# Both norms of the rows between two attentions from one set of statistics

**Profiler page.** One profiled execution on the slowest core, in us unless ns is written; L12 is line 12 of the kernel. 1 busy time (PEld: TensorE's weight loads), 2 busy tenths in 40 slices (PEclk: granted clock), 3 DMA queues, 4 the chain that ended last, 5 costly groups with the idle time before them and its releaser, 6 DMA issues. The chain is left out here.

```text
span 1035.5 us, 17421 instructions; the slowest of 8 cores (1021.3 to 1035.5 us)
## 1 busy us (share of the span) xinstructions
PE 904.2 (87%) x6540; PEld 616.2 (60%) x6540; DVE 683.4 (66%) x1426; ACT 561.6 (54%) x1200; POOL 199.1 (19%) x126
## 2 busy tenths in 40 slices
PE   4088799999999999999998487869999999679997
PEld 3056456545555544545423466656777777579997
DVE  3367587789889998899400567685656555366775
ACT  2115445655676676677766245664544444446664
POOL 3415014101100000000000145770200000134442
PEclk9679699899999998999969688999999999789999
DMA  5725322500160000000000222104000000435500
GB/s 146 177 68 126 58 66 64 93 17 17 43 117 17 17 10 8 2 1 1 2 1 27 106 78 81 46 1 170 22 1 1 2 1 2 200 121 214 208 7 11
DMA packets 23748, 60.78 MB, mean 59 GB/s; under 512 B 4976, under 2 KB 6640, under 8 KB 22640
## 3 DMA queue, kind: packets, MB, share of 16 engines
q1 hardware_dynamic: 23664, 59.67, 19.8%
HBM read 50.21 MB, written 8.65 MB: 57 GB/s over the span
## 5 line engine op out<-in xcount | busy, mean ns | idle before, releaser
L827 DVE TENSOR_REDUCE mx_a<-ring_aa 128x1 f32<-128x512 f32 (+2 forms) x576 | 337.9, 651 | 67.5 <-PE ring_aa L596 36.5
L755 ACT ACTIVATE p_a<-ps_aa 128x512 f32<-128x512 f32 (+3 forms) x640 | 294.2, 540 | 157.6 <-PE ps_aa L682 80.4
L642 PE MATMUL ring_aa<-K_a,Q_a 48*128 48x512 f32 (+2 forms) x640 | 206.1, 446 | 37.2 <-DMA Q_a<-qk_a 34.7
L682 PE MATMUL ps_aa<-Q_a,K_a 50*128 50x512 f32 (+2 forms) x640 | 224.8, 460 | 5.2 <-ACT p_a L755 2.4
L682 PEld LDWEIGHTS ps_aa<-Q_a,K_a 50*128 50x128 f32 x640 | 101.8, 193 | 99.3 <-ACT p_a L755 74.6
L701 PE MATMUL po_aa<-p_a,spare 128*17 128x512 f32 (+3 forms) x1280 | 150.0, 571 | 0.0
L642 PEld LDWEIGHTS ring_aa<-K_a,Q_a 48*128 48x128 f32 x640 | 103.2, 196 | 70.3 <-DMA Q_a<-qk_a 35.1
L1534 PEld LDWEIGHTS b_po<-V_b,b_pT 128*128 128x128 f32 x576 | 73.3, 191 | 34.8 <-issue 33.4
L1499 PE MATMUL b_ps<-K_b,O_then_Q 128*128 128x512 f32 (+1 forms) x160 | 76.2, 562 | 8.1 <-PEq L1112 8.1
L1534 PE MATMUL b_po<-V_b,b_pT 128*128 128x128 f32 x576 | 78.2, 276 | 3.9 <-DVE b_o L1655 3.8
L1628 DVE TENSOR_REDUCE b_mx<-b_ps 128x1 f32<-128x512 f32 (+1 forms) x80 | 50.9, 636 | 42.2 <-PE b_ps L1499 25.7
(11 more groups left out here) (213 smaller groups left out, 1624.4 us busy)
## 6 DMA issues: line engine op xcount, KB each, us to landing
e_w<-in_w_experts SPq DMA_DIRECT2D x5, 2688.0 KB, 9.6
spare<-in_w_experts SPq DMA_DIRECT2D x3, 2688.0 KB, 9.3
qk_a<-fr_r_hi SPq DMA_DIRECT2D x16, 256.0 KB, 2.8
qk_a<-fr_r_lo SPq DMA_DIRECT2D x16, 256.0 KB, 3.1
K_a<-qk_a SPq DMA_DIRECT2D x32, 128.0 KB, 6.1
Q_a<-qk_a SPq DMA_DIRECT2D x32, 128.0 KB, 4.2
O_then_Q<-in_x SPq DMA_DIRECT2D x4, 512.0 KB, 11.0
K_a<-qk_a SPq DMA_DIRECT2D x32, 64.0 KB, 5.8
```

The source lines that it names most:

```text
L642: return nc.tensor.matmul(bank[:, out:out + wide], Q[s, n % NQR, st, t * P:(t + 1) * P], K[s, 2 * g + st, c * CH:c * CH + wide], start=Tru ...
L682: last = nc.tensor.matmul(bank[:, s0:CH], K[s, 2 * g + st, kt * P:(kt + 1) * P], Q[s, n % NQR, st, s0:CH], start=True, stop=not diagonal, ...
L755: nc.scalar.activation(p[:, u % NPU, h, c0:CH], ps[:, b % NSB, c0:CH], ACT.Exp, scale=SCALE_A).then_inc(exped, 1)
L827: nc.vector.tensor_reduce(top, scores, axis=AX.X, op=ALU.max).then_inc(free(step), 1)
```

**Starting point.**

- median of 3 executions: 1035.23 us (1031.35 to 1087.6)
- the profiled execution, its own time: 1037.27 us
- its span, slowest core (core 2): 1035.5 us
- spans of the 8 cores: 1021.3 to 1035.5 us
- mean granted TensorE clock, core 2: 0.918
- busy: TensorE, VectorE, ScalarE, GpSimd: 87%, 66%, 54%, 19%
- TensorE busy in 580-600, 600-620, 620-640 us: 9.86, 16.27, 13.07 us of 20
- VectorE busy in the same: 14.47, 12.87, 14.74 us
- granted clock in the same: 0.66, 0.83, 0.76

**Reference program.**

```python
x = x + _layernorm(_L0_attn_ref(_layernorm(x), w_qkv, w_o))
x = x + _layernorm(_L0_ffn_ref(_layernorm(x), ln_w, ff_ln_w, wq, wk, wv, wo, gate_w, w1, w3, w2))

def _layernorm(x, axis=-1, eps=1e-05):
    m = jnp.mean(x, axis=axis, keepdims=True)
    v = jnp.var(x, axis=axis, keepdims=True)
    return (x - m) / jnp.sqrt(v + eps)

def _L0_ffn_ref(x, ...):          # x is R here
    residual = x
    h = rmsnorm(x, ln_w)          # x * rsqrt(mean(x * x) + 1e-05) * ln_w
    q, k, v = h @ wq, h @ wk, h @ wv
    ...                           # rotation, causal softmax, o
    x = o @ wo + residual
    residual = x
    h = rmsnorm(x, ff_ln_w)
    ...                           # 8 experts, the best 2 of each row
    return out + residual
```

**Patch.** For each block, only the statistics of x are taken besides those of the projection. ScalarE's second root is now that of (1 + 1e-05) * variance + 1e-10, which covers both norms at once, and the normed rows are made from x by one scale and one offset, both kept in two buffers. R is not made for the whole block; own rows of x are stored, and R is made from them once, on VectorE, in the query section. The rows of x of block c+2 are loaded once block c has been normed, since they take its buffer. In the expert stage the two roots are taken as a power of -1/2 on GpSimd, which leaves out ScalarE's root and VectorE's reciprocal.

```diff
     moments(nc, chain, core, tiles, src)
+    chain.link(nc.vector.tensor_scalar(core.rstd[:, 0:tiles, :], core.mv[:, 0:tiles, 1:2], EPS, None, ALU.add))
     chain.eng.wait_ge(rooted, answer)
-    chain.link(nc.vector.reciprocal(core.rstd[:, 0:tiles, :], core.rstd[:, 0:tiles, :]))
...
     mean, ms = core.mv[:, 0:tiles, 0:1], core.rstd[:, 0:tiles, :]
     chain.link(nc.vector.tensor_tensor(ms, mean, mean, ALU.mult))
-    chain.link(nc.vector.tensor_tensor(ms, ms, core.mv[:, 0:tiles, 1:2], ALU.add))
+    chain.link(nc.vector.scalar_tensor_tensor(ms, ms, EPS, core.mv[:, 0:tiles, 1:2], ALU.add, ALU.add))
     chain.eng.wait_ge(rooted, answer)
-    chain.link(nc.vector.reciprocal(ms, ms))
 LN_LINKS, LN_AT = 3, 2
-RMS_LINKS, RMS_AT = 5, 4
+RMS_LINKS = 4
...
                 nc.vector.memset(core.eps[:], EPS).then_inc(set_up, 1)
+                nc.vector.memset(core.eps2[:], EPS * EPS)
+                nc.vector.memset(core.minus_half[:], -0.5)
                 nc.vector.memset(po[:], 0.0).then_inc(po_cleared, 1)
...
-    LINKS = LN_LINKS + 2 + LN_LINKS + RMS_LINKS
-    ROOT_AT = (LN_AT, LN_LINKS + 2 + LN_AT, 2 * LN_LINKS + 2 + RMS_AT)
-    SCALE_AT, ADDED_AT = ROOT_AT[2] + 1, LN_LINKS + 2
+    LINKS = LN_LINKS + 2 + LN_LINKS + 1
+    ROOT_AT = (LN_AT, LN_LINKS + 2 + LN_AT)
+    ADDED_AT = LN_LINKS + 2
     def __init__(self, core, O_all, x_in, wo_in):
         self.core, self.nc, self.O_all, self.x_in, self.wo_in = core, core.nc, O_all, x_in, wo_in
-        rows = core.spare[:, 0:4 * TPC * D].rearrange("p (n t d) -> p n t d", n=4, t=TPC)
-        self.x, self.R, self.xn = rows[:, 0:2, :, :], rows[:, 2, :, :], rows[:, 3, :, :]
+        rows = core.spare[:, 0:3 * TPC * D].rearrange("p (n t d) -> p n t d", n=3, t=TPC)
+        self.x, self.xn = rows[:, 0:2, :, :], rows[:, 2, :, :]
         self.shift = core.shift
         self.x_loaded = [core.sem(f"or_x_loaded{i}") for i in range(2)]
         self.wo_loaded, self.wo_high, self.wo_low = (core.sem(f"or_{n}") for n in ("wo_loaded", "wo_high", "wo_low"))
         self.turned = core.sem("or_turned")
         self.hi, self.lo, self.y_done = (core.sem(f"or_{n}") for n in ("hi", "lo", "y_done"))
-        self.chained, self.rooted, self.R_done = (core.sem(f"or_{n}") for n in ("chained", "rooted", "R_done"))
+        self.chained, self.rooted = core.sem("or_chained"), core.sem("or_rooted")
...
     def root(self, act, c, k):
         core = self.core
-        src = core.rstd[:] if k == 2 else core.mv[:, :, 1:2]
         act.wait_ge(self.chained, c * self.LINKS + self.ROOT_AT[k])
         if k == 0:
-            wait(act, self.scaled, c)
-        self.nc.scalar.activation(core.rstd[:], src, ACT.Sqrt, bias=core.eps[:]).then_inc(self.rooted, 1)
+            ins = self.nc.scalar.activation(core.rstd[:], core.mv[:, :, 1:2], ACT.Sqrt, bias=core.eps[:])
+        else:
+            ins = self.nc.scalar.activation(core.rstd[:], core.mv[:, :, 1:2], ACT.Sqrt, bias=core.eps2[:], scale=1.0 + EPS)
+        ins.then_inc(self.rooted, 1)
...
     def norms(self, dve, chain, c, py):
-        nc, core, shift, R = self.nc, self.core, self.shift, self.R
+        nc, core, shift = self.nc, self.core, self.shift
+        scale, offset = core.scales[:, c % 2, 0, :, :], core.scales[:, c % 2, 1, :, :]
         xc = lambda t: self.x[:, c % 2, t, :]
         y = lambda t: py[:, t // 2, (t % 2) * D:(t % 2 + 1) * D]
-        def reciprocal_root(k):
-            dve.wait_ge(self.rooted, 3 * c + k + 1)
-            chain.link(nc.vector.reciprocal(core.rstd[:], core.rstd[:]))
         dve.wait_ge(self.y_done, c + 1)
         moments(nc, chain, core, TPC, y)
         yield
-        reciprocal_root(0)
+        dve.wait_ge(self.rooted, 2 * c + 1)
+        chain.link(nc.vector.reciprocal(core.rstd[:], core.rstd[:]))
...
         moments(nc, chain, core, TPC, xc)
         yield
-        reciprocal_root(1)
-        wait(dve, self.own_stored, c * 2 * TPC * 16)
-        for t in range(TPC):
-            last = nc.vector.tensor_scalar(R[:, t, :], xc(t), core.mv[:, t, 0:1], core.rstd[:, t, :], ALU.subtract, ALU.mult)
-        last.then_inc(self.R_done, 1)
-        dve.wait_ge(self.R_done, c + 1)
-        moments(nc, chain, core, TPC, lambda t: R[:, t, :])
-        mean, ms = core.mv[:, :, 0:1], core.rstd[:]
-        chain.link(nc.vector.tensor_tensor(ms, mean, mean, ALU.mult))
-        chain.link(nc.vector.tensor_tensor(ms, ms, core.mv[:, :, 1:2], ALU.add))
-        yield
-        reciprocal_root(2)
+        dve.wait_ge(self.rooted, 2 * c + 2)
+        wait(dve, self.scaled, c - 1)
+        chain.link(nc.vector.reciprocal(scale, core.rstd[:]))
+        chain.link(nc.vector.scalar_tensor_tensor(offset, core.mv[:, :, 0:1], -1.0, scale, ALU.mult, ALU.mult))
         assert chain.n == (c + 1) * self.LINKS, chain.n
         yield
+    def residual_root(self, act):
+        core = self.core
+        act.wait_ge(self.chained, NC * self.LINKS + LN_AT)
+        self.nc.scalar.activation(core.rstd[:, 0:OT, :], core.mv[:, 0:OT, 1:2], ACT.Sqrt, bias=core.eps[:]).then_inc(self.rooted, 1)
+    def residual(self, dve, chain):
+        nc, core = self.nc, self.core
+        dve.wait_ge(self.own_stored, NC * TPC * 16)
+        moments(nc, chain, core, OT, lambda t: core.X[:, t, :])
+        dve.wait_ge(self.rooted, 2 * NC + 1)
+        chain.link(nc.vector.reciprocal(core.rstd[:, 0:OT, :], core.rstd[:, 0:OT, :]))
+        for t in range(OT):
+            last = nc.vector.tensor_scalar(core.R[:, t, :], core.X[:, t, :], core.mv[:, t, 0:1], core.rstd[:, t, :], ALU.subtract, ALU.mult)
+        chain.link(last)
...
                 for c in range(NC):
-                    sp.wait_ge(out_rows.R_done, c + 1)
                     sp.wait_ge(x_done, c + 1)
                     for t in range(TPC):
                         b = c * TPC + t
                         r0 = (b * OWN_B) % P
-                        for dst, src in ((core.X, x_out[0:OWN_B, t, :]), (core.R, R[0:OWN_B, t, :])):
-                            sp.dma_start(dst[r0:r0 + OWN_B, b * OWN_B // P, :], src).then_inc(own_stored, 16)
+                        sp.dma_start(core.X[r0:r0 + OWN_B, b * OWN_B // P, :], x_out[0:OWN_B, t, :]).then_inc(own_stored, 16)
                     if c == NC - 3:
                         for dst, src, loaded in for_queries:
                             sp.dma_start(dst, src).then_inc(loaded, 16)
                     if c + 2 < NC:
+                        sp.wait_ge(normed, c + 1)
                         out_rows.load_x(sp, c + 2)
...
                 for tab, src in ((cos, cos_q_in), (sin, sin_q_in)):
                     sp.dma_start(tab[:, NC % 2, :], src.rearrange("p a b -> p (a b)")).then_inc(tab_loaded[NC % 2], 16)
-                sp.wait_ge(own_stored, NC * 2 * TPC * 16)
+                sp.wait_ge(own_stored, NC * TPC * 16)
...
                 def norm_h(c):
-                    act.wait_ge(chained, c * LINKS + SCALE_AT)
+                    act.wait_ge(chained, (c + 1) * LINKS)
                     wait(act, h_turned, c)
                     for t in range(TPC):
-                        last = nc.scalar.activation(xn[:, t, :], R[:, t, :], ACT.Copy, scale=core.rstd[:, t, :])
+                        last = nc.scalar.activation(xn[:, t, :], x[:, c % 2, t, :], ACT.Identity, bias=scales[:, c % 2, 1, t, :],
+                                                    scale=scales[:, c % 2, 0, t, :])
                     last.then_inc(normed, 1)
...
                 out_rows.root(act, 0, 0)
                 out_rows.root(act, 0, 1)
-                out_rows.root(act, 0, 2)
+                norm_h(0)
                 act.wait_ge(w_loaded, 16)
...
                     if c + 2 < NC:
                         out_rows.high_part(act, c + 2, tr)
-                    if c + 1 < NC:
-                        out_rows.root(act, c + 1, 2)
                     if c + 1 < NC:
...
                     if n < 2:
                         high_queries(2 + n)
+                    if n == 3:
+                        out_rows.residual_root(act)
             @block.gpsimd
             def _(pool):
                 def shift_x(c):
                     pool.wait_ge(chained, c * LINKS + ADDED_AT)
-                    wait(pool, own_stored, c * 2 * TPC * 16)
+                    wait(pool, own_stored, c * TPC * 16)
                     nc.gpsimd.tensor_tensor(x_out[:], x[:, c % 2, :, :], out_rows.shift[:].broadcast_to([P, TPC, D]), ALU.add).then_inc(x_done, 1)
-                pool.wait_ge(chained, SCALE_AT)
-                nc.gpsimd.tensor_tensor(xn, R, core.rstd[:].broadcast_to([P, TPC, D]), ALU.mult).then_inc(normed, 1)
+                shift_x(0)
                 low_weights(pool, 1)
-                shift_x(0)
                 for c in range(NC):
...
                 steps = out_rows.first_steps(dve, py)
                 out_rows.low_part(dve, 1, tr)
-                for _ in range(4):
-                    next(steps)
+                next(steps)
+                next(steps)
```

(23 more changed lines are left out.)

**Predicted.** Between the attentions TensorE was taken to wait on VectorE's order of work. Gains of 16.3 us, less 2.5 for the residual, plus 0.5 in the expert stage, gave 14.3 us off 1035.2: 1021 us, range 1011 to 1031.

**Effect.** Change in run time: -1.0%.

The changed kernel took 1027.49 us (median of 20 executions, 1017.95 to 1074.13); the kernel before took 1035.38 us (median of 20, 1026.2 to 1112.84). The ratio is 0.9899, 95% interval 0.9872 to 0.9926: about 10.5 us of 1035 less (7.7 to 13.2). Medians hold executions in which the cores of one die had a lower granted clock; the ratios here leave those out.

A forecast was written before the change was run, and what follows sets the result against it.

The forecast's parts named there:

- the cosine products behind the R work: Between the attentions, VectorE makes R (3.41 us) and its statistics before multiplying the next projection by the cosines, so TensorE waits.
- scale and offset would be ready sooner: In each block, the norm's scale and offset were to be ready two small operations after the second root.
- The waits listed: TensorE's largest waits between the attentions, given as 7.5, 7.0, 5.8 and 3.1 us.
- The waits in the blocks: Between the attentions, 4.0 us of 7.5, 6.0 of 7.0 and all of 3.1 us of TensorE's waits were to go.
- the projection's waits: TensorE's 7.5 us wait, of which 4.0 us were counted, as the other half has the chain before the removed part.
- the cosine products': TensorE's 7.0 us of waits between the attentions, of which 6.0 us were counted as gained.
- the low parts': TensorE's 3.1 us wait between the attentions, all of which was counted as gained.
- The head: Start of the middle stage: about 6 us of work goes, a ScalarE norm of about 1.7 comes; 3.2 of 5.8 us gained.
- The residual: Query section: the residual for own rows returns on VectorE, which runs without a gap there, costing about 2.5 us.
- The expert stage: The 1.28 us table load leaves the path: 0.5 us gained at the first root, nothing at the last.

**Why the prediction held as a sum, and where its terms were off.**

The forecast was 1021 us, 1011 to 1031, by 14.3 us off 1035.2. Measured were 1027.5 us as a median and a ratio of 0.9899 (0.9872 to 0.9926), which is 10.5 us. The direction and the range held; of the mechanism, the forecast named the right work, but only the smaller part of the way in which it costs time. The main cause of the gain is that VectorE no longer makes R and its statistics for every block: with that work put back for three of the four blocks, the kernel took 1.0016 of the time of the kernel before.

**Main cause: the work was right, its path only in part.** It was said that VectorE's second set of statistics and R set TensorE's waits between the attentions. Put back on VectorE for blocks 1 to 3 of the changed kernel, ahead of the norm's offset, this work made the middle stage 122.8 us for 106.4 (120.1 before), and the whole took 1.0016 (0.9976 to 1.0056) of the kernel before: nothing of the gain was left. Put back behind the offset, it made the stage 113.5 us. So of the 16.3 us that the work costs there, 9.2 come from a norm that is ready later, on which ScalarE's swaps and TensorE's transposes wait, and 7.1 from VectorE's time. The forecast had named the cosine products behind the R work as the link. That is the smaller part, the 7.1: with the work behind the offset the second cosine product of a block came right after it, and TensorE waited 6.2 us for cosine products instead of 2.4 (core 0). That scale and offset would be ready sooner it also said, but not which wait this would shorten, and this is the larger part. Part of the order alone gives nothing: with the first cosine product of blocks 1 and 2 put ahead of the R work and nothing removed, the stage was 123.2 us, 3.1 longer than before. The kernel with the work put back ahead keeps that order too, which is why the work costs more there than the 13.7 us that the stage gained.

**The waits listed: two were left out.** The forecast called 7.5, 7.0, 5.8 and 3.1 us the largest waits of TensorE in the stage. The same view has one of 8.1 us, at the end of the stage for the last rotated query sums, and one of 6.3 us in the head. The second stayed at 6.3 us. The first grew to 10.0 us, since the residual is made ahead of those sums.

**The waits in the blocks: the term was near by its total, wrong in its parts.** It took 4.0 us from the projection's waits, 6.0 from the cosine products' and 3.1 from the low parts', 13.1 in all; the three blocks became 14.2 us shorter. The projection gave 5.6. Of the cosine products' 7.0 us only 5.1 lie within the blocks, and they became 2.4; the other 1.9 come later and stayed. The low parts' wait grew from 3.1 to 4.5, since TensorE came earlier to a chain of ScalarE and VectorE that was no shorter. So TensorE's time without work fell by 7.6 us on the two cores compared (15.7 to 8.2), and its busy time for nearly the same matmuls by 6.6 (52.7 to 46.1), with the granted clock from 0.85, 0.79 and 0.91 to 0.92, 1.00 and 1.00; by the medians of the 8 cores it is 9.5 and 4.7 us. The sum had no term for the second. How much of it made the blocks shorter stays open: with the work put back behind the offset, the third block took 17.1 to 17.2 us both where TensorE was busy for 10.1 us at a granted clock of 1.00 and where it was busy for 12.7 us at 0.80, the slower matmuls filling what was a wait, while in the kernel before a difference of 2.3 us went with 1.0 us of length. That 13.1 came near 14.2 is in part luck.

**The head: half of what was counted.** 3.2 of 5.8 us were counted; it became 1.5 us shorter (17.0 and 15.6 us; TensorE's first key product 18.6 and 17.1 us after the start). The transposes' wait of 5.8 us fell to 1.8, but a new one of 2.2 us for the low part of the normed rows came in. ScalarE now makes the norm (2.08 us, about 1.7 counted) ahead of the high parts of the weights, so these begin only 1.7 us earlier (10.2 for 11.9 us after the start). And GpSimd, which no longer makes the norm's product first, began its half of the low parts 0.03 us ahead of VectorE's, and VectorE's took 3.43 us instead of 1.43. With GpSimd held back until VectorE was done, VectorE's took 1.23 us, the first key product came another 1.2 us earlier, and the middle stage was 2.0 us shorter.

**The residual: right.** 2.5 us counted on a VectorE without gaps, 2.4 us of operations in the trace, the query section 1.9 us longer.

**The expert stage: this step failed.** 0.5 us gained at the first root and nothing at the last were counted, with GpSimd's power unpriced. The power took 0.7 us and VectorE waited 0.90 us for it, where it had waited 1.11 us and then made a reciprocal of 0.17 us, so about 0.4 us were gained there. But TensorE's first transpose came 1.04 us later (4.45 for 3.41 us) and the end of the last root's chain 0.45 us later. What the missing table load let start was GpSimd's split of weights, right on top of VectorE's product (2.07 us for 0.62). With that split held back the product took 0.62 us again, and the first transpose came 3.0 us after the statistics, sooner than in the kernel before. All behind the middle stage was 0.4 us longer on the mean of the cores, less than the 1.5 us that the two ends lost; what gave the rest back was not tried. With these roots put back on ScalarE alone the ratio was 0.9823 (0.9758 to 0.9889), which doesn't settle what they cost: that stage differs by up to 3 us between cores and kernels with the same code.

**The difference that stays open.** The middle stage gave 13.7 us by the medians of the cores (forecast 13.8). The profiled executions as a whole lost 12.6 us on the mean of the cores and 12.5 on the slowest, which lies within the 7.7 to 13.2 us of the timed ratio, near its upper end. Where the first attention ends differs between cores by up to 16 us with the same code, and the metric is the slowest core; whether this makes up the 2 us to the ratio's 10.5 was not tested.

**What to carry to other kernels.**

Where an engine in the middle of a chain does work for two consumers, ask which result the others wait for, and make that first or with the least work: here 9.2 of the 16.3 us that the work cost were a later norm, and 7.1 VectorE's time. Moving the work without removing it may only move the wait to the next block. When an operation is taken off the path, look at what starts in its place and on which other engine's operation it falls. When TensorE is faster after a change, compare cores of one kernel that ran the same block at different clocks before counting its busy time as a gain.

**What the runs showed of the hardware.**

- A VectorE operation can lose more to GpSimd than it takes itself: 3.43 us for 1.23 (128x1024, both inputs in SBUF), 2.07 for 0.62 (two of 128x256, one input). R for a block took 1.38 us in the head of the kernel before and 2.96 to 3.42 us in its blocks, where GpSimd was at work; with the work put back behind the norm it took up to 4.97 us.
- Even the smallest are hit: the offset of 128x4 takes 0.16 us, and 0.68 and 0.98 us beside GpSimd's rotation of 1.3 us an operation. It stands ahead of the norm that all wait for.
- In the same place the engine that started first lost little: before, VectorE began 0.3 us ahead and took 1.43 us, and GpSimd took 3.35; in the changed kernel GpSimd began 0.03 us ahead and took 2.37, and VectorE 3.43. One after the other they took 1.23 and 2.35 us.
- A power of -1/2 over 128x2 takes 0.7 us on GpSimd, and VectorE waits 0.9 us for it. With ScalarE's root of 0.30 us VectorE waits 0.43 us and makes a reciprocal of 0.17 us. At the last root, where no table load stands in the way, VectorE's product begins 1.08 us after the statistics over GpSimd, with one small addition ahead of it, and 0.63 us after them over ScalarE.
- A slower TensorE need not lengthen a stage that waits for others: 12.69 us of work at a granted clock of 0.80 and 10.10 us at 1.00 fill blocks of 17.14 and 17.16 us, with the same 46 matmul records.
- The lengths of the blocks agree between cores within 0.1 us for most blocks and within 0.5 us for nearly all, while the same first attention ends from 564 to 581 us: stage lengths told apart kernels that differ by 2 us where the timed executions could not.
